# Two attention tiles projected in the last window, and a plain product for the last tile of the second feed-forward

### What does this kernel compute?

```
x: 16 sequences x 2048 tokens x 1024
h = square(relu(layernorm(x) @ W_fc.T))            # 1024 -> 4096
y = h @ W_proj.T                                   # 4096 -> 1024
x = x + 0.5 * spikes(y)    # five steps of a leaky neuron: a count of 5 thresholds of y
x = x + causal_attention(layernorm(x), 16 heads of 64) @ W_o.T + b_o
x = x + 0.5 * spikes(square(relu(layernorm(x) @ W_fc.T)) @ W_proj.T)
```

### What does the change do?

The projection of tile 5 leaves the window of tile 6 and runs at the start of the fillers of the window of tile 7, ahead of that of tile 6. The normalised attention of tile 7 goes to a third buffer (one of the three for large weights), since tile 5's is still in use. With that, block 5 of the third stage's first weights is loaded after the last projection group. The last tile's second product is plain, quarter by quarter of the output; the two blocks of weights that the seven-product form has overwritten are loaded again ahead of it into tiles of block differences, and the last quarter is counted and stored in two halves.

```diff
@@ -33,7 +33,8 @@
 def window_groups(w):
 
     g = []
-    o = [("o", j, hf, 8) for j in range(4) for hf in range(2)] if w >= 1 else []
+    tiles = {NT - 2: (), NT - 1: (NT - 3, NT - 2)}.get(w, (w - 1,) if w >= 1 else ())
+    o = [("o", 4 * t + j, hf, 8) for t in tiles for j in range(4) for hf in range(2)]
     if w + 1 < NT:
 
         for p in range(8):
...
@@ -195,9 +197,9 @@
 WBIG = []
 WBIG_AT = {}
 for _w in range(-1, NT):
-    if _w >= 1:
+    if _w >= 1 and _w != NT - 2:
         WBIG_AT[_w, "o"] = len(WBIG)
-        WBIG += [("wo", _h, GNO[_w, "o", 3, 1] if _w < NT - 1 else len(GROUPS)) for _h in range(2)]
+        WBIG += [("wo", _h, ONO[4 * _w - 1, 1] if _w < NT - 1 else len(GROUPS)) for _h in range(2)]
     if _w + 1 < NT:
         WBIG_AT[_w, "v"] = len(WBIG)
         WBIG += [("wv", _h, GNO[_w, "v", 3, _h]) for _h in range(2)]
@@ -966,11 +968,33 @@
                                   start=fk == 0, stop=fk == 31)
             x.then_inc(f["y_psum"], 1)
 
-        for i in range(1, NT):
+        def right(fk, b):
+            q, c = fk % 16 // 4, fk % 4
+            if fk // 16 == b:
+                return b4(t, b, b, q)[:, c, :]
+            return t4(t, 1 - b, q)[:, c, :]
+
+        for i in range(1, NT - 1):
             g1(i, 0, 32)
             if i == 1:
                 pe.wait_ge(f["y_read"], 4)
             g2_pe(pe, t, f, i)
+        g1(NT - 1, 0, 32)
+        pe.wait_ge(f["m_read"], 8 * (NT - 2))
+        for k, (a, b) in enumerate(QUARTER):
+            if k >= 2:
+                pe.wait_ge(f["y_read"], 4 + k - 1)
+            for r in range(2):
+                for fk in range(32):
+                    if k == 0 and r == 0:
+                        pe.wait_ge(f["h_done"], 32 * (NT - 1) + fk + 1)
+                    if r == 0 and (k, fk // 16) in ((0, 0), (1, 1)) and fk % 4 == 0:
+                        pe.wait_ge(f["wp_in"][fk // 4], 32)
+                    x = pe.matmul(PB[4 + 2 * (k % 2) + r],
+                                  h[:, fk * TOK + a * 256 + r * 128:fk * TOK + a * 256 + (r + 1) * 128],
+                                  right(fk, b), start=fk == 0, stop=fk == 31)
+                if r or k == 3:
+                    x.then_inc(f["y_psum"], 1)
 
     def ffn3_act(a):
         t, f = f3, FS[1]
@@ -994,7 +1018,7 @@
                 if i == 0 and fk in (12, 14, 16, 17):
                     ln_rstd(a, 2, 4 * (NT - 1) + (12, 14, 16, 17).index(fk))
             square(32 * i + 31)
-            if i:
+            if 0 < i < NT - 1:
                 copy3(a, t, f, i)
                 copy4(a, t, f, i)
 
...
@@ -1039,9 +1063,19 @@
                 sums.s6(i, q)
             sums.c21(i)
             sums.quarter(i, 1)
-        sums.c22(NT - 1)
-        sums.quarter(NT - 1, 2)
-        sums.quarter(NT - 1, 3)
+        sums.c22(NT - 2)
+        sums.quarter(NT - 2, 2)
+        sums.quarter(NT - 2, 3)
+        for k in range(3):
+            n = 4 * (NT - 1) + k
+            v.wait_ge(f["y_psum"], 4 + k + 1)
+            sums.counted(PW[2 + k % 2][:], t["xr"][n % 3][:], 1024, f["y_read"], 4 + k + 1,
+                         (f["xr_in"][n % 3], 16 * (n // 3 + 1)))
+        n = NBLK - 1
+        for r in range(2):
+            v.wait_ge(f["y_psum"], 8 + r)
+            sums.counted(PB[6 + r], t["xr"][n % 3][:, 512 * r:512 * r + 512], 512, f["y_read"], 8 + r,
+                         (f["xr_in"][n % 3], 16 * (n // 3 + 1)))
 
     def lnt_load(sp, t, src, dst, s):
         sp.dma_start_transpose(out=c3(dst, 8), in_=src[t * TOK:(t + 1) * TOK, :]).then_inc(s, 16)
@@ -1217,17 +1251,25 @@
 
         for n in range(3):
             g.dma_start(out=c3(t["xr"][n], 2), in_=quarter_of(d_x2, n)).then_inc(f["xr_in"][n], 16)
-        for n in range(4 * NT):
+        for n in range(4 * NT - 1):
             g.wait_ge(f["x_new"], n + 1)
             g.dma_start(out=quarter_of(d_out, n), in_=c3(t["xr"][n % 3], 2)).then_inc(f["xr_out"][n % 3], 16)
             if n + 3 < 4 * NT:
                 g.wait_ge(f["xr_out"][n % 3], 16 * (n // 3 + 1))
                 g.dma_start(out=c3(t["xr"][n % 3], 2), in_=quarter_of(d_x2, n + 3)).then_inc(f["xr_in"][n % 3], 16)
+        n = NBLK - 1
+        for r in range(2):
+            g.wait_ge(f["x_new"], n + 1 + r)
+            g.dma_start(out=d_out[n - 1 + r, :, 512:1024], in_=t["xr"][n % 3][:, 512 * r:512 * r + 512]
+                        ).then_inc(f["xr_out"][n % 3], 16)
 
     def xr_all_out(e, f):
         for i in range(3):
             e.wait_ge(f["xr_out"][i], 16 * len(range(i, NBLK, 3)))
 
+
+    def att_of(t):
+        return awb[NBIG % 3] if t == NT - 1 else aatt[t % 2]
 
     def fill_pe(pe, w):
 
@@ -1263,11 +1305,11 @@
                         yield
             elif kind == "o":
                 s = WBIG_AT[w, kind] + b
-                if a == 0:
+                if a % 4 == 0:
                     pe.wait_ge(wb_in[s % 3], 16 * (s // 3 + 1))
-                    pe.wait_ge(AS["att"], 16 * w)
+                    pe.wait_ge(AS["att"], 16 * (a // 4 + 1))
                 for p in range(8):
-                    x = pe.matmul(ps, aatt[(w - 1) % 2][:, p * TOK + a * 128:p * TOK + (a + 1) * 128],
+                    x = pe.matmul(ps, att_of(a // 4)[:, p * TOK + a % 4 * 128:p * TOK + (a % 4 + 1) * 128],
                                   awb[s % 3][:, p * 512:(p + 1) * 512], start=p == 0, stop=p == 7)
                     if p < 7:
                         yield
...
@@ -1579,7 +1620,7 @@
             w, p = n // 8, n % 8
             g.wait_ge(AS[f"rb_in{n % 2}"], 16 * (n // 2 + 1))
             for hh in range(2):
-                g.tensor_tensor(aatt[w % 2][hh * 64:hh * 64 + 64, p * TOK:(p + 1) * TOK],
+                g.tensor_tensor(att_of(w)[hh * 64:hh * 64 + 64, p * TOK:(p + 1) * TOK],
                                 au[n % 2][0:64, hh * 512:(hh + 1) * 512], arb[n % 2][:, hh * 512:(hh + 1) * 512],
                                 OP.mult).then_inc(AS["att"], 1)
                 g.wait_ge(AS["att"], 2 * n + hh + 1)
@@ -1642,7 +1683,7 @@
                 n = STEP0[w] + s
                 if w == NT - 1 and s == 0:
 
-                    for j in (0, 1, 2, 5):
+                    for j in (0, 1, 2):
                         wfc_load(sp, j)
                     sp.wait_ge(AS["s_psum"], STEP0[NT - 1])
                     wfc_load(sp, 3)
@@ -1674,7 +1715,7 @@
         x_load(NBLK - 1)
         x_store(NBLK - 3)
         sp.wait_ge(AS["f_psum"], len(GROUPS))
-        for j in (6, 7):
+        for j in (5, 6, 7):
             wfc_load(sp, j)
         for n in range(NBLK - 2, NBLK):
             x_store(n)
@@ -1690,6 +1731,16 @@
                 if u == 16 * (t - 1) + 4:
                     sp.wait_ge(f["h_psum"], 32 * t)
                     lnt_load(sp, t, d_xn2, f3["lnt"], f["lnt_in"][0])
+                    if t == NT - 1:
+                        for b in (1, 0):
+                            if b:
+                                sp.wait_ge(f["m_psum"], 16 * (NT - 3) + 4)
+                            else:
+                                sp.wait_ge(f["s_used"], 12 * (NT - 3) + 8)
+                            for q in range(4):
+                                k = 4 * (1 - b) + q
+                                sp.dma_start(out=t4(f3, 1 - b, q), in_=d_wprb[k].rearrange("p (c n) -> p c n", c=4)[:, :, 512 * b:512 * b + 512]
+                                             ).then_inc(f["wp_in"][k], 16)
                 sp.wait_ge(f["h_psum"], 2 * u + 2 if u < 4 else 2 * (u + 16) - 6)
                 c = 2 * (u % 16)
                 sp.dma_start(out=c3(f3["wfc"][u % 4 // 2], 4)[:, 2 * (u % 2):2 * (u % 2) + 2, :],
...
```

More of the change, by code:

```diff
@@ L62 @@
 GNO = {(_g[0], _g[1], _g[2], _g[3]): _i for _i, _g in enumerate(GROUPS)}
+ONO = {(_g[2], _g[3]): _i for _i, _g in enumerate(GROUPS) if _g[1] == "o"}
 def of_kind(kinds):
@@ L151, in plan @@
             if kind == "o":
-                m = 4 * (kw - 1) + a
+                m = a
                 waiting.append((n, ("beff", m, b)))
@@ L1439, in beff @@
             xh = ax[n % 3][:, hf * 512:(hf + 1) * 512]
-            taken(v, GNO[n // 4 + 1, "o", n % 4, hf])
+            taken(v, ONO[n, hf])
             st.inc(v.tensor_tensor(xh, xh, abeff[:, hf * 512:(hf + 1) * 512], OP.add))
@@ L1485, in group @@
             elif kind == "o":
-                n = 4 * (w - 1) + a
+                n = a
                 xh = ax[n % 3][:, b * 512:(b + 1) * 512]
@@ L1559, in att_dve @@
         for i in range(G0[NT], G0[NT + 1]):
-            _, kind, a, b, _n = GROUPS[i]
-            n = 4 * (NT - 1) + a
+            _, kind, n, b, _n = GROUPS[i]
             group(i)
@@ L1564, in att_dve @@
             stat(n, b)
-            if b == 0 and a:
+            if b == 0 and n % 4:
                 norm(n - 1)
@@ L1755, in _ @@
             ffn3_pool(g)
-            xr_all_out(g, FS[1])
+            for i, n in enumerate((11, 12, 10)):
+                g.wait_ge(FS[1]["xr_out"][i], 16 * n)
     return nc
```

### Where does the old version spend its time?

The page is one execution under the profiler, slowest core; times in us unless marked ns, Lnnn a source line. Parts: engine busy times, 40 slices in busy tenths (PEclk is TensorE's granted clock), DMA queues, the critical chain, the costliest instruction groups (busy, mean ns, idle before and its releaser), DMA issues.

```text
span 2860.2 us, 40833 instructions; the slowest of 8 cores (2809.5 to 2860.2 us)
## 1 busy us (share of the span) xinstructions
PE 2724.8 (95%) x12608; PEld 1134.9 (40%) x12608; DVE 1454.7 (51%) x2123; ACT 1323.1 (46%) x1957; POOL 424.1 (15%) x555
## 2 busy tenths in 40 slices
PE   7999999999999889999998989989999999999996
PEld 3444444444444333333333333323444444444442
DVE  2078566576575545453436554422364355346346
ACT  4242452442542335567773457788422532442340
POOL 2120110110110133222123322222000000000000
PEclk8889999999999999999999999999999999999998
DMA  9966675675764544442245452522832543543440
GB/s 177 187 218 152 191 191 132 189 190 128 197 183 126 169 137 133 131 144 90 90 129 161 128 174 90 171 58 89 262 125 81 177 140 87 162 150 99 145 133 37
DMA packets 236238, 411.27 MB, mean 144 GB/s; under 512 B 110016, under 2 KB 110048, under 8 KB 228608
## 3 DMA queue, kind: packets, MB, share of 16 engines
q1 hardware_dynamic: 196496, 274.80, 32.9%
q0 software_dynamic: 39536, 133.87, 17.7%
HBM read 326.29 MB, written 92.54 MB: 146 GB/s over the span
## 4 chain that ended last, share of the span: by engine, by line
PE 80%; DMA 10%; DVE 3%; issue 3%; ACT 2%; POOL 1%; DVEq 0%; ACTq 0%; SPq 0%; POOLq 0%
PE pw L424 23%; PE pw L942 15%; PE pw L665 14%; PE pw L1342 8%; PE pw L1251 6%; PE pw L1318 4%; DMA f1ring<-wfcb 3%; PE pw L1260 3%; PE pw L1270 2%; PE pw L625 2%; ACT ae L1411 2%; DMA aden<-au 2%; PE pw L963 2%; DMA den<-arcp 2%; DMA arb<-den 2%
## 5 line engine op out<-in xcount | busy, mean ns | idle before, releaser
L1411 ACT ACTIVATE ae<-pw,anegc 128x1024 bf16<-128x1024 f32 (+3 forms) x640 | 615.8, 988 | 347.8 <-PE pw L1318 239.0
L942 PE MATMUL pw<-f3lnt,f3wfc 128*128 128x512 bf16 x2048 | 444.5, 379 | 0.0
L665 PE MATMUL pw<-f1lnt,f1ring 128*128 128x512 bf16 x1648 | 365.8, 384 | 16.5 <-DMA f1ring<-wfcb 16.5
L1342 PE MATMUL pw<-ae,av 128*65 128x512 bf16 (+3 forms) x1280 | 347.6, 362 | 8.6 <-DVE ae L1550 8.2
L991 ACT ACTIVATE f3r<-pw 128x512 f32<-128x512 f32 x256 | 152.8, 597 | 352.3 <-PE pw L942 351.8
L694 ACT ACTIVATE f1r<-pw 128x512 f32<-128x512 f32 x256 | 152.9, 597 | 324.7 <-PE pw L665 297.7
L942 PEld LDWEIGHTS pw<-f3lnt,f3wfc 128*128 128x128 bf16 x2048 | 200.4, 98 | 241.6
L1251 PE MATMUL pw<-alnt,awqk 128*128 128x512 bf16 x1024 | 270.8, 386 | 16.8 <-DVE ak L1480 5.4
L665 PEld LDWEIGHTS pw<-f1lnt,f1ring 128*128 128x128 bf16 x1648 | 162.2, 99 | 218.3 <-issue 35.5
L1318 PE MATMUL pw<-aq,ak 64*128 64x512 bf16 (+3 forms) x1280 | 231.6, 358 | 12.5 <-ACT ae L1411 5.5
L696 ACT ACTIVATE f1h<-f1r 128x512 bf16<-128x512 f32 x256 | 161.2, 630 | 23.8 <-ACT f1r L694 0.4
(11 more groups left out here) (148 smaller groups left out, 3017.0 us busy)
## 6 DMA issues: line engine op xcount, KB each, us to landing
f3wfc<-wfcb SPq DMA_DIRECT2D x112, 512.0 KB, 4.1
f1ring<-wfcb SPq DMA_DIRECT2D x192, 256.0 KB, 6.0
x<-f1xr POOLq DMA_DIRECT2D x32, 512.0 KB, 6.4
awqk<-wqb SPq DMA_DIRECT2D x64, 256.0 KB, 2.9
awqk<-wkb SPq DMA_DIRECT2D x64, 256.0 KB, 2.7
awb<-wvb SPq DMA_DIRECT2D x16, 1024.0 KB, 6.5
awb<-wob SPq DMA_DIRECT2D x16, 1024.0 KB, 6.3
ax<-x SPq DMA_DIRECT2D x32, 512.0 KB, 4.3
```

Of the source, the lines that this page charges most:

```text
L665: x = pe.matmul(PB[fk % 4], w, lnt1(i)[:, dk * TOK:(dk + 1) * TOK], start=dk == 0, stop=dk == 7)
L942: x = pe.matmul(PB[fk % 4], w, t["lnt"][:, dk * TOK:(dk + 1) * TOK], start=dk == 0, stop=dk == 7)
L1342: x = pe.matmul(PB[4 + hh][0:65, u0:512], vt[:, (sc % 4) * 1040 + (2 * p + hh) * 65:(sc % 4) * 1040 + (2 * p + hh + 1) * 65], ae[n % 4][:, ...
L1411: a.activation(c3(ae[n % 4], 2)[:, :, u0:512], c3(PW[n % 2], 2)[:, :, u0:512], AF.Exp, bias=a_negc[w % 2][:, p:p + 1], scale=0.125).then_i ...
```

### How long did it take before?

| | |
|---|---|
| time before, 2 runs | 2863.61 and 3279.55 us (median 3071.58) |
| the profiled execution | 2862.33 us |
| its span, slowest core | 2860.2 us (cores 2809.5 to 2860.2) |
| TensorE busy | 2724.8 us, 95% |
| VectorE busy | 1454.7 us, 51% |
| ScalarE busy | 1323.1 us, 46% |
| GpSimd busy | 424.1 us, 15% |
| window of tile 6 | 1707.1 to 1844.1 us |
| window of tile 7 | 1844.1 to about 1986 us |

### Faster or slower?

The edit saved 0.5% of the run time.

The changed kernel takes 2846.56 us (median of 43 runs, 2814.42 to 3284.68), the kernel before 2856.42 us (42 runs, 2827.70 to 3279.55). The medians are over all runs, some of them disturbed; the ratio is formed from undisturbed runs alone: 0.995, 95% interval 0.9926 to 0.9973. That is 14 us less (0.005 x 2856), between 8 and 21. The forecast was 22.

What follows compares the result with a forecast made beforehand. TensorE was taken to bound tile 6's window, ScalarE to come first in tile 7's. From 2863.6 us, -13.8 + 0 - 9.6 + 1.5 = -22 gave 2842 us, range 2832 to 2858.

Steps and rivals of the forecast that it cites:

- Tile 6's window: Window of tile 6: TensorE sets the time; leaving out 64 products at 0.216 us each gains 13.8 us.
- 15 us of room for 13.8: Window of tile 7: TensorE has about 15 us of room for 13.8 put in; window sum 0, give or take 5.
- 2 us for the side work: Window of tile 7: eight more half-block chains on VectorE and four more small ScalarE pairs cost about 2 us.
- The wait of 4 us for tile 6's normalised attention: Window of tile 7: TensorE's wait of 4.03 us goes, since tile 5's products now come first.
- The end: Last tile's second product: plain form takes 6.8 us more, tail falls from 24.4 us to 8; net gain 9.6 us.
- The late load of a weight block: Third stage: weight load number 5 starts only after the last projection product, 6.9 us ahead of use; perhaps 1.5 us lost.
- The other side: Window of tile 7: denser products delay each of some 100 exponentials by 0.3 us and eat both gains: 2872 us.

### Why was the prediction right about the direction and too large in size?

The main cause of the measured outcome, 14 us less where 22 were forecast, is that moving 64 products from tile 6's window to tile 7's is a gain of 12.4 us against a cost of 5.8, where the cost had been put at zero. TensorE has room for 0.6 of a product in a full step of tile 7's window, and the change puts 1.28 there. The plain last product brings 8 us, and the move loses 2 of them at the start of the third stage.

1. *Tile 6's window is bound by TensorE and gives back each product moved out, 13.8 us.* Right in kind: 137.0 to 124.6 us on every core, so 12.4, or 0.19 us a product and not 0.216. Of the other 1.4 us the traces show most: TensorE's waits in this window rose from 1.8 to 3.1 us, as it now waits 2.0 us for masks that VectorE lays over the exponentials, and waited 0.4 before. No run tried it.

2. *Tile 7's window has 15 us of room for 13.8, so it stays as it is.* This is the step that failed. The window grew from 141.5 to 147.3 us. The room had been read from TensorE's busy time in the window, corrected by a guess. A step of this window is a pair of score products on 64 rows, then a pair of value products on 128 rows. In the trace the score pair takes 0.32 us until the value pair starts, where one product of that length takes 0.216, and the value pair takes 0.55 until the next scores when no filler is between: together 0.87 us of TensorE, against 1.00 us for ScalarE's pace. A filler makes it 1.09 us. So a full step has room for 0.6 of a filler (0.13 of 0.216 us), and the schedule puts 1.28 into each of 100 steps and none into the other 28. The Trainium skill, page "TensorEngine Tiling (Array Packing)", section Key Properties, says that changing the tiling mode drains TensorE; the 0.1 us that the score pair takes beyond a product of its length agrees with that, though no run here changed the mode by itself.
   - With half of each full exponential left out, ScalarE was busy 34 us less, and the pairs of heads with fillers still took 18.0 us, or 18.4 and 19.4 where ScalarE waits for a variance: TensorE is the limit in their full steps.
   - With the same products spread over 120 steps in place of 100, the window took 142.6 us, 1.1 above the kernel before, and ScalarE's waits for variances, 4.7 us in the changed kernel, were gone too. The run doesn't divide its 4.7 us between the two.
   - With tile 5's additions, statistics and logarithms left out, it took 146.4 us where TensorE's clock stayed up, for 147.2 with them: that work costs 0.8 us, by one wait for a variance, and nothing else behind a full TensorE.
   - With 112 of the 128 filler products left out it still took 141.9, in part because ScalarE waits for variances, 5.1 us in three places, in a placement that the move created, and in part because the clock fell to half for 3.4 us once or twice on every core; the kernel before had no wait for a variance in this window. The forecast had 2 us for the side work and didn't see that a wait of ScalarE stops the exponentials behind it.

   The two limits overlap and don't add. A pair of heads without fillers takes 16.5 us after the change. Over seven pairs on the slowest core, the kernel before lies 7.6 us above that (6.0 of it in the one pair with the wait for tile 6's attention), the changed kernel 12.8: six pairs with fillers at 1.5 each, and 3.8 more in the three with a wait for a variance.

3. *The wait of 4 us for tile 6's normalised attention goes.* Right, and worth more than put down, for a reason that the forecast didn't have: the wait also cost clock. In it TensorE's granted clock fell to half, and a pair of score products took 0.54 us until its value pair, where 0.32 is usual. The pair of heads took 22.5 us, 4.0 of them the wait and, by an estimate from its neighbours at 17.0, 1.5 the low clock; after the change it took 18.0. Without this gain the change would have cost tile 7's window about 10 us (5.8 + 4.5, an estimate).

4. *The end: 6.8 us more of products, 16.4 less of tail, 9.6 net.* Right in kind: the last tile's second product and what follows took 72.9 us before and 64.4 after, 8.5 less. The product took 55.4 us as forecast. The tail was mis-sized, 9.1 us for 8: its six passes of half the width took 4.7 us for 3.7, since four of them took 3.08 and not half of 5.21 (six at half the mean of those four full ones would already be 3.9). The store took 4.1 for 4.3.

5. *The late load of a weight block costs 1.5 us.* About right in sum (with the move alone, the third stage took 875.9 us for 874.0), wrong in place: over all cores of the changed kernel and of the one with the move alone, TensorE waited 0 to 2.0 us for that block, up to 4.1 us for blocks of the second weights, which are loaded after it, and up to 1.4 for tile 7's attention. Before, it waited for none of these. On the two cores where the third stage took longest (881.0 and 880.8 us) the clock also fell to 0.50, for 3.4 us, in or behind the wait of 4 us.

6. *The other side: denser fillers delay 100 steps by 0.3 us.* The cost was there, smaller and by another limit. Six pairs of heads took 1.5 us more each, 0.1 us a step and not 0.3, because TensorE's idle 0.13 us of a step takes up the first part of each filler. It is TensorE that is full in these steps, and not ScalarE that is late: with half of the exponential left out a step with one filler still took 1.09 us.

### What carries over to other kernels?

Judge the room for fillers step by step, by the distance between the starts of instructions in a step without a filler on both engines, and not from the busy share of a window: here TensorE was "88% busy" and had room for only 0.6 of a product in a full step. Spread what fills over all steps that have room; filling 20 of the 28 empty steps took 4.7 us off, together with the waits that went by it. And when work moves, look at what waits in order on the engine that sets the pace: a small instruction of ScalarE that needs a late result from VectorE stops the exponentials behind it. A wait of TensorE can also cost more than its length: look at the granted clock behind it before it is priced.

### What did the runs show of the hardware that had not been expected?

- A pass of VectorE that compares 1024 columns took 1.22 us when it read them from the product's accumulators and 0.69 us from its own working memory (both 32 bit in, 16 bit out); 512 columns from the accumulators took 0.69 us. The plain form reads accumulators in this pass, the seven-product form a copy.
- A transfer of 4 KB (the sums of a head pair), 1.9 us in the median of tile 7's window, took 6.6 us at the start of the third stage, where several large loads are under way (5.0 us in the kernel before); all of tile 7's last normalisation waits behind it.
- In tile 7's window the eight cores of one execution fall into two groups, 1.4 to 1.6 us apart (147.2 and 148.7 in the changed kernel, 146.4 and 148.0 without tile 5's side work). The granted clock tells them apart: 1.00 over the whole window in the short group, and a stretch of 3.4 us at 0.50 (1.2 GHz) in the long one, which came after TensorE had waited 1.8 us for an exponential. The cores of the short group had the same wait. Before the change the clock fell on all eight cores, during the wait for tile 6's attention (2.5 to 5.8 us) or, on one core, 0.2 us behind it. Why one core's clock falls and another's does not, behind the same wait, stays open.
